# The spectral transforms of a convolution kernel as 64x64 tiles of the PE array, in one group per step

**Profile.** One profiled execution on the slowest core, in us unless ns is written; L12 is line 12 of the kernel. 1 busy time (PEld: TensorE's weight loads), 2 busy tenths in 40 slices (PEclk: granted clock), 3 DMA queues, 4 the chain that ended last, 5 costly groups with the idle time before them and its releaser, 6 DMA issues.

```text
span 1668.5 us, 21365 instructions
## 1 busy us (share of the span) xinstructions
PE 1607.4 (96%) x7094; PEld 1289.8 (77%) x7094; DVE 1492.5 (89%) x1113; ACT 1227.5 (74%) x975; POOL 18.8 (1%) x26
## 2 busy tenths in 40 slices
PE   2999999999999999999998999999999999999888
PEld 1777777777777777777776888888888888888676
DVE  6999889889889889898888999999999999999757
ACT  4978778877887887888766777777777777788521
POOL 0000000000000000000000000000000000000021
PEclk9999999999999999999998999999999999999979
DMA  6898988888888988989886999999999999999500
GB/s 263 330 335 325 339 325 332 329 328 329 329 331 326 339 322 335 329 326 334 326 331 233 376 376 377 376 377 375 384 377 376 377 372 375 422 385 382 222 1 26
DMA packets 75266, 544.42 MB, mean 326 GB/s; under 512 B 8370, under 2 KB 8499, under 8 KB 9396
## 3 DMA queue, kind: packets, MB, share of 16 engines
q1 hardware_dynamic: 74964, 542.96, 85.7%
q10 hardware_dynamic: 288, 1.28, 0.2%
HBM read 543.15 MB, written 1.05 MB: 326 GB/s over the span
## 4 chain that ended last, share of the span: by engine, by line
PE 94%; DVE 3%; ACT 1%; issue 1%; DMA 1%; POOL 0%; SPq 0%; DVEq 0%; ACTq 0%; POOLq 0%
PE bank L924 28%; PE bank L926 28%; PE bank L925 28%; PE bank L943 2%; PE bank L954 2%; PE bank L949 2%; PE bank L959 2%; PE bank L1091 1%; PE bank L990 1%; DVE w_lo L645 1%; PE bank L1047 1%; PE bank L1119 1%; DMA store<-in_x 1%; PE bank L1054 1%; ACT w_hi L361 0%
## 5 line engine op out<-in xcount | busy, mean ns | idle before, releaser
L645 DVE TENSOR_TENSOR w_lo<-arena,w_hi 128x2048 fp32r<-128x2048 f32 x512 | 1153.1, 2285 | 102.1 <-ACT w_hi L361 101.9
L361 ACT ACTIVATE w_hi<-arena 128x2048 fp32r<-128x2048 f32 x512 | 965.4, 1909 | 126.8 <-PE bank L926 117.4
L924 PE MATMUL bank<-w_hi,x_hi 128*128 128x512 f32 x1536 | 644.6, 420 | 4.6 <-DVE w_lo L645 2.7
L926 PE MATMUL bank<-w_hi,x_lo 128*128 128x512 f32 x1536 | 601.3, 391 | 0.0
L925 PE MATMUL bank<-w_lo,x_hi 128*128 128x512 f32 x1536 | 599.9, 391 | 0.0
L924 PEld LDWEIGHTS bank<-w_hi,x_hi 128*128 128x128 f32 x1536 | 288.8, 188 | 85.0 <-DVE w_lo L645 17.2
L925 PEld LDWEIGHTS bank<-w_lo,x_hi 128*128 128x128 f32 x1536 | 289.0, 188 | 79.4 <-issue 23.1
L926 PEld LDWEIGHTS bank<-w_hi,x_lo 128*128 128x128 f32 x1536 | 288.6, 188 | 62.4
L924 PE MATMUL bank<-w_hi,o_hi 128*128 128x512 f32 x512 | 205.0, 400 | 10.8 <-DVE w_lo L645 10.8
L926 PE MATMUL bank<-w_hi,o_lo 128*128 128x512 f32 x512 | 201.9, 394 | 0.0
L925 PE MATMUL bank<-w_lo,o_hi 128*128 128x512 f32 x512 | 201.4, 393 | 0.0
(11 more groups left out here) (141 smaller groups left out, 823.5 us busy)
## 6 DMA issues: line engine op xcount, KB each, us to landing
arena<-in_L_conv_Wq SPq DMA_DIRECT2D x128, 1024.0 KB, 4.8
arena<-in_L_conv_Wk SPq DMA_DIRECT2D x128, 1024.0 KB, 4.8
arena<-in_L_conv_Wv SPq DMA_DIRECT2D x128, 1024.0 KB, 4.8
arena<-in_L_conv_Wo SPq DMA_DIRECT2D x128, 1024.0 KB, 4.8
store<-in_L_conv_kernel SPq DMA_DIRECT2D x1, 2048.0 KB, 14.7
store<-in_end_const SPq DMA_DIRECT2D x1, 1556.0 KB
store<-in_x SPq DMA_DIRECT2D x2, 512.0 KB, 7.2
store<-in_L_conv_bo ACTq DMA_DIRECT2D x1, 1024.0 KB, 9.1
```

The source lines that it names most:

```text
L361: s_.activation(w_hi[:, g, :], ring[:, slot, :], ACT.Copy).then_inc(hi_done, 1)
L645: v.tensor_tensor(w_lo[:, slot, :], ring[:, slot, :], w_hi[:, g, :].bitcast(f32), ALU.subtract).then_inc(lo_done, 1)
L924: t_.matmul(acc, a_hi, hi, start=start, stop=False)
L926: last = t_.matmul(acc, a_lo, hi, start=False, stop=stop)
```

**Old kernel.**

- median of 3 runs: 1668.08 us (1667.08 to 1670.19)
- the profiled execution's own time: 1670.29 us
- its span: 1668.5 us
- TensorE matmuls busy: 1607.4 us, 96%
- VectorE busy: 1492.5 us, 89%
- ScalarE busy: 1227.5 us, 74%
- share of the chain that ended last: PE 94%, DVE 3%

**Task.**

```
q = _proj_heads(xn, Wq, bq)
k = _proj_heads(xn, Wk, bk)
v = _proj_heads(xn, Wv, bv)
q_fft = jnp.fft.rfft2(_x_to_patch(q))
k_fft = jnp.fft.rfft2(_x_to_patch(k))
out = jnp.fft.irfft2(q_fft * k_fft, s=(P, P))
out = _patch_to_x(out)
out = _ln(out, ln2_scale, ln2_bias)
o = v * out
...
y = _patch_conv(o, Wo, bo)
...
return y + x
```

**Modification.** All transforms run as matmuls on 64x64 tiles of the array (64 rows of operands, 64 columns of weights), each over 256 columns. The 16 tile matmuls of a step stand in one group behind the sixth of the eight sub-blocks of the Q tile: `back` of the dim before last (8), then the q spectrum (4) and the k spectrum (4) of the dim before. k gets a buffer of its own, `col_k`. `back` adds two products in PSUM, from `prod_re` and `prod_im`, so VectorE no longer sums them and ScalarE no longer makes a swapped copy of k. The waits of the group stand ahead of the last big matmul before it. The centring and the sums over dims move to later places in the step, and one dim later.

```diff
+            def spectrum(modes, col):
+
+                for h in range(2):
+                    rows = slice(64 * h, 64 * h + 64)
+                    for half in range(2):
+                        last = t_.matmul(modes[64 * half:64 * half + 64, h, :], fwd[rows], col[rows, bass.ts(half, 256)],
+                                         start=True, stop=True)
+                return last
...
+            def spectra(e):
+                spectrum(q_modes, col_buf)
+                spectrum(k_modes, col_k).then_inc(spec_mm, 1)
...
-                t_.matmul(bank[BACK][:, :], inv, prod_re[:, :], start=True, stop=True).then_inc(back_mm, 1)
...
+            def back(e):
+                for prod, mat, first in ((prod_re, inv_re, True), (prod_im, inv_im, False)):
+                    for half in range(2):
+                        rows = slice(64 * half, 64 * half + 64)
+                        for h in range(2):
+                            last = t_.matmul(back_y[64 * h:64 * h + 64, half, :], mat[rows], prod[rows, bass.ts(h, 256)],
+                                             start=first, stop=not first)
+                last.then_inc(back_mm, 1)
...
+            def tiled(d, with_back):
+                if with_back:
+                    back(d - 2)
+                spectra(d - 1)
+
+            def qk(d, before):
                 need(pe, row_ready, 2 * d - 1)
                 for u in range(SUBS):
...
+                    due = u == 5 and before
+                    blocks((d, 0), u, patch(Q_ACC), due and (lambda: tiled_waits(d, before > 1)))
+                    if u == 2 and before:
                         turn(2 * d - 1)
-                    if u == 5 and not first:
-                        k_spectrum(d - 1)
+                    if due:
+                        tiled(d, before > 1)
                 need(pe, row_ready, 2 * d)
                 for u in range(SUBS):
                     blocks((d, 1), u, patch(K_ACC))
-                    if u == 1 and not first:
-                        back(d - 1)
                     if u == 2:
                         turn(2 * d)
-                    if u == 5:
-                        q_spectrum(d)
...
-            def swap_k(e):
-                act.wait_ge(k_spec_mm, e + 1)
-                s_.activation(k_swap[0:64, :], bank[K_SPEC][64:128, :], ACT.Copy)
-                s_.activation(k_swap[64:128, :], bank[K_SPEC][0:64, :], ACT.Copy).then_inc(k_swapped, 1)
+            def q_spectrum(d):
+                act.wait_ge(spec_mm, d + 1)
+                need(act, prod_ready, d)
+                s_.activation(halves(q_spec[:, :]), q_modes, ACT.Copy)
+                for quarter in range(4):
+                    dst, other = 32 * quarter, 32 * (quarter ^ 1)
+                    last = s_.activation(halves(q_swap[dst:dst + 32, :]), q_modes[other:other + 32], ACT.Copy)
+                last.then_inc(q_spec_ready, 1)
...
-                v.tensor_tensor(prod_re[:, :], bank[K_SPEC][:, :], q_spec[:, :], ALU.mult)
-                v.tensor_tensor(prod_im[:, :], k_swap[:, :], q_swap[:, :], ALU.mult).then_inc(cross_ready, 1)
-                dve.wait_ge(cross_ready, e + 1)
-                v.tensor_tensor(prod_re[:, :], prod_re[:, :], prod_im[:, :], ALU.add).then_inc(prod_ready, 1)
+                v.tensor_tensor(halves(prod_re[:, :]), k_modes, halves(q_spec[:, :]), ALU.mult)
+
+            def product_im(e):
+                v.tensor_tensor(halves(prod_im[:, :]), k_modes, halves(q_swap[:, :]), ALU.mult).then_inc(prod_ready, 1)
```

More of the change, by code:

```diff
@@ L45 @@
 K_AT = 24
-SMALL = 3 * DIM * CH + 2 + 2 * DIM + 1
+SMALL = 3 * DIM * CH + 2 + 2 * DIM
 def dft_constants():
@@ L60, in dft_constants @@
     ang = lambda uv: 2 * np.pi * ((uv[0] * pi + uv[1] * pj) % P) / P
-    fwd, inv = (np.zeros((PIX, PIX)) for _ in range(2))
+    fwd, inv_re, inv_im = (np.zeros((PIX, PIX)) for _ in range(3))
     half, singles = PIX // 2, len(own) // 2
[L63 to L66, removed]
+    for i, uv in enumerate(own):
+        r = i // singles * half + i % singles
+        fwd[:, r] = np.cos(ang(uv))
+        inv_re[r] = np.cos(ang(uv)) / PIX
     for i, uv in enumerate(pair):
@@ L69, in dft_constants @@
         fwd[:, r], fwd[:, half + r] = np.cos(ang(uv)), -np.sin(ang(uv))
[L70 to L82, removed]
+        inv_re[r], inv_re[half + r] = 2 * np.cos(ang(uv)) / PIX, -2 * np.cos(ang(uv)) / PIX
+        inv_im[r] = inv_im[half + r] = -2 * np.sin(ang(uv)) / PIX
+    both = lambda a: np.tile(a, (HP, 1))
+    start = [both(fwd), both(inv_re), both(inv_im), eye, batch_sum]
     gh, gw = np.divmod(np.arange(PIX), P)
@@ L147, in program @@
         x_lo = sb("x_lo", [128, KC, TOK], f32r)
-        k_swap_at = -(-nc.sbuf_base // 32) * 32
-        k_swap = sb("k_swap", [128, M])
-        o_hi = nc.alloc_sbuf_tensor_at("o_hi", [128, M], f32r, offset=k_swap_at)
+        col_k_at = -(-nc.sbuf_base // 32) * 32
+        col_k = sb("col_k", [128, M])
+        o_hi = nc.alloc_sbuf_tensor_at("o_hi", [128, M], f32r, offset=col_k_at)
         o_lo = nc.alloc_sbuf_tensor_at("o_lo", [128, M], f32r, offset=q_swap_at)
@@ L159, in program @@
         sum_sq = sb("sum_sq", [128, M])
-        const = sb("const", [128, 4, 128])
+        const = sb("const", [128, 3 * PIX + 2 * 128])
         small = sb("small", [128, SMALL])
@@ L163, in program @@
         ln1_col = small[:, 3 * DIM * CH:3 * DIM * CH + 2]
-        ln2_row = small[:, 3 * DIM * CH + 2:SMALL - 1].rearrange("p (n d) -> p n d", n=2)
-        im_sign = small[:, SMALL - 1:SMALL]
+        ln2_row = small[:, 3 * DIM * CH + 2:].rearrange("p (n d) -> p n d", n=2)
         stat = sb("stat", [128, 256])
-        bank = [ctx.enter_context(nc.psum_tensor(f"bank{i}", [128, 512], f32)) for i in range(8)]
-        fwd, inv, ident, batch_mean = (const[:, i, :] for i in range(4))
-        Q_ACC, K_ACC, COL, Q_SPEC, K_SPEC, BACK, SQ = (0, 1, 2, 3, 4, 6, 7)
+        Q_ACC, K_ACC, COL, SPEC, BACK, SQ = (0, 1, 2, 3, 5, 7)
+        banks = ctx.enter_context(nc.psum_tensor("bank", [128, 8, 512], f32))
+        bank = [banks[:, i, :] for i in range(8)]
+        q_modes, k_modes = (banks[:, SPEC:SPEC + 2, 256 * i:256 * i + 256] for i in range(2))
+        back_y = banks[:, BACK:BACK + 2, 0:256]
+        halves = lambda a: a.rearrange("p (h n) -> p h n", h=2)
+        fwd, inv_re, inv_im = (const[:, bass.ts(i, PIX)] for i in range(3))
+        ident, batch_mean = (const[:, 3 * PIX + 128 * i:3 * PIX + 128 * i + 128] for i in range(2))
         Y0 = 4
@@ L251, in program @@
         row_ready, col_turned, col_ready = sem("row_ready"), sem("col_turned"), sem("col_ready")
-        q_spec_mm, q_spec_ready, k_spec_mm = sem("q_spec_mm"), sem("q_spec_ready"), sem("k_spec_mm")
-        k_swapped, cross_ready, prod_ready = sem("k_swapped"), sem("cross_ready"), sem("prod_ready")
-        back_mm, y_ready = sem("back_mm"), sem("y_ready")
+        spec_mm, q_spec_ready = sem("spec_mm"), sem("q_spec_ready")
+        prod_ready, back_mm, y_ready = sem("prod_ready"), sem("back_mm"), sem("y_ready")
         sq_ready, sums_ready = sem("sq_ready"), sem("sums_ready")
@@ L305, in _ @@
                 sp.dma_start(xt[:, h * FEAT // 2:(h + 1) * FEAT // 2], x[:, h * FEAT // 2:(h + 1) * FEAT // 2]).then_inc(x_in[h], 16)
-            sp.dma_start(const[:, :, :], start_const.rearrange("p (a b) -> p a b", a=4)).then_inc(const_in, 16)
+            sp.dma_start(const[:, :], start_const).then_inc(const_in, 16)
             qk(0)
@@ L387, in _ @@
                 s_.activation(x_hi[:, 4 * g:4 * g + 4, :].rearrange("p a b -> p (a b)"), x_at, ACT.Copy).then_inc(x_split, 1)
-            to_chunks = lambda buf: buf[:, :].rearrange("t (j p h) -> t p j h", j=CH, p=PIX)
+            to_chunks = lambda buf: buf[:, :].rearrange("t (j h p) -> t p j h", j=CH, h=HP)
             from_tile = lambda n: bank[n][:, :].rearrange("t (p j h) -> t p j h", p=PIX, j=CH)
@@ L440, in qk @@
                         resid_group(2 * g + 1)
-                    if g == 1 and before > 2:
-                        squares(d - 2)
+                    if g == 0 and before > 3:
+                        squares(d - 3)
                     if g == 2 and before:
-                        for part in range(3):
-                            q_spectrum(d - 1, part)
                         row_k(d - 1)
@@ L451, in qk @@
                         resid_group(SUBS + 2 * g + 1)
-                    if g == 1 and before:
-                        swap_k(d - 1)
                     if g == 2:
+                        if before:
+                            q_spectrum(d - 1)
                         row_q(d)
             act.wait_ge(plus_ready, 1)
-            for d in range(3):
+            for d in range(4):
                 qk(d, d)
-            with act.Fori(3, DIM) as d:
-                qk(d, 3)
+            with act.Fori(4, DIM) as d:
+                qk(d, 4)
             def v_out(d, subs, acc=Q_ACC):
@@ L481, in _ @@
                 if g == 0:
-                    squares(DIM - 2)
```

(130 more changed lines are left out.)

**Effect.** The edit saved 1.1% of the run time.

The changed kernel takes 1651.62 us (median of 4 runs, 1649.94 to 1653.72), beside 1669.13 us for the kernel before. The ratio is 0.9889, with a 95% interval of 0.987 to 0.9909: 1.1% faster. The prediction was 1708 us, slower. The measured time is near that of its strongest way to the other side, 1650 us.

What follows compares the result with a forecast made beforehand. TensorE's time for the transforms was taken as the bound: 3.7 us streaming and 0.3 us borders make 4.0 us a group, 1.4 us more than before, times 32 steps +45 us; predicted 1708 us, range 1646 to 1722.

Steps and rivals of the forecast that it cites:

- strongest way to the other side: Transform group: passes of different tiles overlap fully, 2.0 us a group, 0.6 us x 32 gained, 1650 us; called nearly as likely.
- What bounds the stage: Q and K stage: TensorE, busy without a gap at full clock, sets the time through how long the transforms take.
- the add and the copies: Q and K stage: work taken from VectorE (90% busy) and ScalarE (80% busy), claimed to be off the path.
- The price before: Transforms of the kernel before: 0.86 us per float32 transform of 512 columns, 2.6 us of a step for three.
- How far the tiles overlap: Tile group: with matmuls started in program order, only two passes run side by side, about 17 x 0.215 = 3.7 us.
- The borders: Ends of the tile group: the array runs empty twice, some 0.16 us each time, 0.3 us in all.
- The end of the stage: End of the last product: coming later, it may add a microsecond or two, less than the rest's uncertainty.

**Why the prediction was wrong.**

The group meant below is the 16 tile matmuls of a step, which stand in one place. A float32 matmul is two passes in the trace, so the group has 32 passes of 256 columns, eight for each of the four tiles.

**What bounds the stage.** The prediction said that TensorE sets the time of the Q and K stage, and that the add and the copies taken from VectorE and ScalarE are off the path. That held: TensorE is busy for all of 400 to 800 us in both kernels. With the new schedule and the spared operations, but three whole-array matmuls in the group (which leave out one of the two products of the way back), the kernel took 1666.9 us, only 0.3% under the kernel before (1671.0 us beside it).

**The price before.** It took 0.86 us for a whole float32 transform of 512 columns and 2.6 us for three. That held: gathered in one group they cost 2.58 us.

**How far the tiles overlap: the step that failed.** The prediction held that TensorE starts matmuls in program order, so that the second pass of a matmul waits for the first and holds up the other tiles, and only two tiles run at a time: 17 passes of 0.215 us one behind another, 3.7 us. In the trace four passes start within 0.02 us, and the next four 0.25 us later; eight passes take 0.43 us, and the streaming of a group 1.72 us. Program order across tiles isn't kept. With the q and k matmuls of one tile written next to each other, the q passes of all four tiles still started first, a group took 2.15 us instead of 2.10, and the kernel 1654.59 us. In the instruction stream compiled from that kernel the k passes of a tile stand ahead of the q passes of the next. So the chip starts a pass on a free tile past one that waits for another tile. The Trainium skill, "TensorE: Matmul & The Clock Gate", in the part on the mechanism of packing small matmuls, says that matmuls start and end in program order; the starts in that run contradict this for matmuls on different tiles, and the measurement decides.

**The borders.** It took 0.3 us for letting the array run empty twice, on going to tiles and on coming back. Measured were 0.37 us per group; with the group in two, a step got 0.37 us longer and the kernel took 1663.77 us. A group of three whole-array matmuls had no such price (2.58 us, three times 0.86 us), so it is that of a change of tiling and back. From the last big matmul's start to the first tile matmul's are 0.32 us where 0.23 us is usual, and 0.34 us behind the first big matmul after them. By the Trainium skill, "TensorEngine Tiling (Array Packing)", Key Properties, changing the tiling mode drains the engine. The longer distances fit this; that the array is empty in them the trace can't show, as the ends of matmuls are modelled.

**The main cause of the outcome.** TensorE spends 2.10 us of a step on the transforms instead of 2.60 us, since four 64x64 tiles stream at once. 0.50 us times 31 groups are 15.5 us of the 17.5 us gained. With whole-array matmuls in the same place the gain shrinks from 1.1% to 0.3%. These 0.3% belong to the gathering, the waits placed ahead of the group and the spared operations; they weren't taken apart, and the place of the waits alone wasn't tried. They show as slightly shorter distances between the big matmuls (0.2277 us on average where it was 0.2288), for a reason that stays open.

**The end of the stage.** A microsecond or two was expected from the later last product. TensorE's wait at the end of the stage grew from 8.5 to 9.5 us; that the later product is the reason wasn't tested.

**The sum.** The prediction's terms don't add up to its 1708 us: 1668 us and 45 us more are 1713 us, and the microsecond or two of the end would raise that. No reason for the lower figure is given. Its rival had four tiles at a time, 2.0 us for the group and 1650 us for the kernel, and this mechanism is what the traces show. That its time was met within 2 us is in part luck: it took 19 us from the transforms, where they gave 15.5 us, and part of the rest came from the shorter distances between big matmuls, which it didn't have. What separated the two times was one question, two tiles at a time or four.

**What to carry to other kernels.**

When a block-diagonal float32 matmul on the whole array is on TensorE's path, look at how much of the array it fills with zeros: as four 64x64 tiles the same columns stream four at a time. Count the price of going over to tiles and back (0.37 us here) and gather the tile matmuls so that it is paid once; in two groups of a step, more than half of the gain was gone (the kernel was 0.5% faster than before instead of 1.1%). The order of the tile matmuls within a group needed little care here: 0.05 us of a group.

**What the runs showed of the hardware.**

- Matmuls on different tiles overtake each other: with q and k written and compiled in turn for each tile, all eight q passes started before the first k pass (from 420.63 us on, against 421.06 us).
- Four 64x64 tiles stream float32 at once without slowing each other: 8 passes of 256 columns in 0.43 us, the time that one whole-array pass of 512 columns takes.
- Weight loads aren't the limit: a group has 32 of them, 0.13 us each by the records. One behind another that would be 4.2 us, but those of different tiles overlap too (eight in 0.37 us), and they fit under the 1.72 us of streaming:

```profile
493.42 0.37 PEld L959 LDWEIGHTS bank<-prod_im,const 64*64 64x64 f32 x8
493.85 0.37 PEld L938 LDWEIGHTS bank<-col_buf,const 64*64 64x64 f32 x8
```

- ScalarE's copy out of PSUM into `row_buf` got slower, from a mean of 634 ns to 1116 ns. It reads in the same order as before, but pairs of its output that lay next to each other now lie 64 elements apart. No cost of it is seen, as TensorE has no gap between 400 and 800 us and ScalarE is 82% busy there:

```profile
L397 ACT ACTIVATE row_buf<-bank 128x512 f32<-128x512 f32 x64 | 40.6, 634 | 1.6 <-PE bank L926 0.8
L392 ACT ACTIVATE row_buf<-bank 128x512 f32<-128x512 f32 x64 | 71.4, 1116 | 28.7 <-PE bank L913 27.8
```
